# Attention tail: each group's value matmuls for all key tiles issued in one burst in the last two steps of each attention layer

## The diff under test

The condition under which a step uses the single-place form takes in the last two steps of a layer and what follows them (the step base+32 issues the last group of the last sequence).

```diff
     VALUES_AT = {x: (t,) for t, x in enumerate(at["values"])}
     ONE_BURST = {at["values"][-2]: tuple(range(KT))}
-    bursts = lambda s: ONE_BURST if isinstance(s, int) and s < base + 2 else VALUES_AT
+    bursts = lambda s: ONE_BURST if isinstance(s, int) and (s < base + 2 or s >= base + NB - 2) else VALUES_AT
```

## What the kernel has to compute

```python
q, k, v = heads(x @ Wq.T), heads(x @ Wk.T), heads(x @ Wv.T)   # 16 heads of 8
attn = softmax(q @ k.T / sqrt(8))                              # 256 x 256, or 256 x 512 in the cross layer
x = x + merge(attn @ v)                                        # self-attention has an output matmul too
```

## Baseline

| | |
|---|---|
| median of 3 runs | 3998.08 us (3980.19 to 4007.1) |
| profiled execution: time, span | 4016.89 us, 4015.0 us |
| TensorE (PE) busy | 3756.2 us, 94% |
| VectorE (DVE) busy | 2971.7 us, 74% |
| ScalarE (ACT) busy | 2183.1 us, 54% |
| GpSimd (POOL) busy | 1544.1 us, 38% |
| value matmuls (line 1109) | 8192 instructions, 659.4 us busy, mean 398 ns |
| exponentials (line 1204) | 2048 instructions, 1155.4 us busy, mean 597 ns |
| granted TensorE clock, mean | 0.947 of full speed |

### Its profile

How to read it: one execution, slowest core, us unless ns; L and a number is a source line. 1 busy time by engine, 2 the same in 40 slices (tenths; PEclk the granted TensorE clock), 3 DMA queues, 4 the chain that set the end, 5 groups by cost and what they waited for, 6 DMA issues and landing times.

```text
span 4015.0 us, 94371 instructions
## 1 busy us (share of the span) xinstructions
PE 3756.2 (94%) x28272; PEld 2542.4 (63%) x28272; DVE 2971.7 (74%) x7803; ACT 2183.1 (54%) x4713; POOL 1544.1 (38%) x2997
## 2 busy tenths in 40 slices
PE   6999999799997999998999799999879999999998
PEld 4777777698884656556888655555563444444438
DVE  3777777588876888865888677788548888888855
ACT  4666666333322666664333156666643777777775
POOL 2344344365444555533444444444252122112106
PEclk8999999799996999988999889999986999999999
DMA  4111111122214444431222244444111111111101
GB/s 128 54 42 53 53 42 53 43 78 81 84 64 89 90 93 93 89 67 54 85 84 82 68 94 89 92 95 97 22 25 40 33 34 29 33 34 32 31 9 42
DMA packets 129908, 251.06 MB, mean 63 GB/s; under 512 B 25333, under 2 KB 105117, under 8 KB 105501
## 3 DMA queue, kind: packets, MB, share of 16 engines
q1 hardware_dynamic: 125380, 245.77, 23.8%
q10 hardware_dynamic: 4288, 2.24, 0.2%
HBM read 208.75 MB, written 39.19 MB: 62 GB/s over the span
## 4 chain that ended last, share of the span: by engine, by line
PE 57%; DMA 13%; DVE 4%; issue 3%; SPq 1%; ACT 1%; POOL 1%; DVEq 0%; ACTq 0%; POOLq 0%
PE bank L642 12%; PE bank L1109 10%; DMA bounce_m<-arena 9%; PE bank L1094 9%; PE bank L1077 6%; PE bank L653 6%; PE bank L1080 3%; DMA arena<-bounce_m 2%; PE bank L1154 2%; DVE arena L1274 1%; PE bank L1173 1%; DMA bounce<-arena 1%; SPq L1392 1%; PE bank L228 1%; PE bank L1142 1%
## 5 line engine op out<-in xcount | busy, mean ns | idle before, releaser
L1204 ACT ACTIVATE arena<-bank 128x512 f32<-128x512 f32 x2048 | 1155.4, 597 | 631.5 <-PE bank L1094 604.8
L1276 DVE TENSOR_REDUCE arena<-bank 128x2 f32<-128x512 f32 x1024 | 683.4, 681 | 254.5 <-PE bank L1080 238.9
L1094 PE MATMUL bank<-arena 75*128 75x256 bf16 x4096 | 798.7, 277 | 45.8 <-DMA arena<-bounce_m 39.6
L1274 DVE TENSOR_REDUCE arena<-bank 128x1 f32<-128x512 f32 x1024 | 663.8, 686 | 158.4 <-PE bank L1077 149.5
L1109 PE MATMUL bank<-arena 128*32 128x256 f32 x8192 | 659.4, 398 | 3.3 <-ACT arena L1212 2.8
L642 PE MATMUL bank<-arena,w 128*128 128x256 f32 x2304 | 567.2, 386 | 5.5 <-POOL arena L813 4.1
L1094 PEld LDWEIGHTS bank<-arena 75*128 75x128 bf16 x4096 | 387.7, 99 | 265.5 <-ACT arena L1204 59.1
L193 POOL TENSOR_TENSOR ln_rstd<-ln_var,neg_half 128x2 f32<-128x2 f32 x256 | 179.3, 700 | 800.3 <-DVE ln_var L188 796.9
L696 ACT ACTIVATE arena<-bank 128x512 f32<-128x512 f32 (+1 forms) x320 | 177.9, 556 | 564.1 <-PE bank L642 529.4
L642 PEld LDWEIGHTS bank<-arena,w 128*128 128x128 f32 x2304 | 416.1, 192 | 62.0 <-issue 7.9
L1080 PE MATMUL bank<-arena 72*128 72x256 bf16 x2048 | 416.6, 290 | 34.0 <-DMA arena<-bounce 27.9
(11 more groups left out here) (159 smaller groups left out, 5841.0 us busy)
## 6 DMA issues: line engine op xcount, KB each, us to landing
arena<-bounce_s SPq DMA_DIRECT2D x64, 1024.0 KB, 4.7
arena<-bounce SPq DMA_DIRECT2D x288, 192.0 KB
arena<-bounce SPq DMA_DIRECT2D x576, 64.0 KB
arena<-bounce_f SPq DMA_DIRECT2D x32, 1024.0 KB, 4.6
bounce<-arena SPq DMA_DIRECT2D x160, 192.0 KB, 2.1
x_res<-L_attn_a_x SPq DMA_DIRECT2D x4, 1024.0 KB, 9.8
out<-x_res SPq DMA_DIRECT2D x32, 128.0 KB, 1.7
bounce_m<-arena SPq DMA_DIRECT2D x96, 24.0 KB, 7.8
```

The lines of the kernel that those rows point to most:

```text
L1094: x = nc.tensor.matmul(bank[ST + (h * UH + m) % 2][:, t * T:(t + 1) * T], kk, qs[0:STACK + M_ROWS, u4, h, :], start=True, stop=True)
L1204: nc.scalar.activation(weights[:, w0:w0 + 2, :].rearrange("p t q -> p (t q)"), bank[ST + (h * UH + m) % 2][:, :], ACT.Exp).then_inc(exp_do ...
L1274: o = nc.vector.tensor_reduce(e.a_max[:, u, h * J + m:h * J + m + 1], src[:, :], X, ALU.max)
L1276: o = nc.vector.tensor_reduce(e.a_max[:, u, h * J:(h + 1) * J], src[:, :].rearrange("p (t k) -> p t k", k=T), X, ALU.max)
```

## On the chip

The kernel needs nearly the same time, 0.37% more.

The changed kernel took 4011.88 us (median of 20 runs, 3988.28 to 4046.0) against 3998.93 us (median of 20, 3980.19 to 4018.97). The ratio is 1.0037, 95% interval 1.0021 to 1.0053: slower by about a third of a per cent. The two profiled executions differ the other way, 4015.55 us with a span of 4013.7 against 4016.89 with 4015.0, so the whole span of one profile can't carry the comparison. From the end of the rotary tail to the start of the plain tail, where both kernels have the same code, the changed kernel's profile took 1009.6 us against 1021.5: the scatter of the other stages is about as large as the effect. The tails can carry it.

A forecast was written before the change was run, and what follows sets the result against it. The prediction took ScalarE, fed through only two score banks, as the nearest limit in the tails of the three attention layers. It added 5 us (cross) and 9 us (self-attention) to 3998 us for 4012 us, range 3988 to 4030 us.

The forecast's parts named there:

- The cross layer, predicted +5 us: Cross-layer tail: 1.6 us ScalarE idle behind a burst instead of 0.95 adds 0.65 us a group, times 8 groups, 5 us.
- nothing in the edit asks for it to fall in a long stretch: Granted clock: a change of over 1% would need it to fall in a long stretch; slower by over 1% got 0.04.
- The self-attention layers, predicted +4.4 us each: Self-attention tails: each group of about 2.9 us grows by 0.55 us, times 8 groups and two layers, 9 us.
- The estimate of 0.75 us idle behind a burst: Self-attention tails: ScalarE idles 0.75 us behind a two-tile burst of 1.07 us, against 0.2 us idle a group before.
- the two score banks: Tails: only two banks feed ScalarE, about 1.1 us of exponentials, which a burst of 1.93 us outlasts.
- The strongest rival, 3990 us: Tails: TensorE is the true limit and joined pieces give back 8 us in all, 3990 us; no separate chance given.

## Afterwards

### Why the prediction was right, and which of its terms were not

The prediction was slower by 14 us, 4012 us; 4011.88 us was measured, ratio 1.0037. The closeness is luck: of its two terms one was almost three times too large, and a loss that it left out made up for it.

**Main cause.** The change acts in the tail of each attention layer, from its last maximum to its last copy of group sums: 26.6 us in a self-attention layer and 47.8 us in the cross layer before, 28.2 and 58.0 us after. There ScalarE's exponentials wait for scores of TensorE, which come through two banks, and TensorE waits for ScalarE to free a bank. A joined burst of value matmuls keeps TensorE from the next score for longer than the exponentials ahead last. ScalarE idles 1.59 us or more behind a burst of 1.93 us (cross layer) and 0.60 us behind one of 1.07 us (self-attention), where it idled about 0.30 and 0.17 us behind a single piece. Right after that TensorE waits for ScalarE again, 0.47 us in the cross layer, so it does not make the loss up. Undoing it layer by layer showed where the time goes: with bursts in the self-attention layers alone their tails took 28.2 us against 26.6 and the cross tail 47.9 against 47.8. Doubling the score banks took the cross tail from 58.0 to 47.1 us with the bursts in place, at a clock of 0.93 against 0.88; less the two slow bursts that is about 44 us, an estimate, against 52.9 us for bursts with two banks at full clock.

**The cross layer, predicted +5 us.** The prediction multiplied the extra idle time of ScalarE behind a burst by eight groups. The mechanism and the size hold at full clock: with unread matmuls put into TensorE's waits the clock stayed at 1.00 and the tail took 52.9 us, 5.1 more than before. What the step lacked is the granted clock. The prediction said only that nothing in the edit asks for it to fall in a long stretch; in the changed kernel it was 0.88 in this tail, and four of nine bursts took 3.0 to 3.6 us at the half level, for another 5.1 us. With the bursts in the cross layer alone it was 0.74 and the tail 64.8 us. The three kernels with bursts of four tiles and nothing in the waits stood at 0.88, 0.74 and 0.93 in the cross tail; the four with spread pieces or bursts of two tiles, and the one with unread matmuls in the waits, at 1.00. Two things speak for TensorE's waits between scores as what brings the fall: the clock stayed when they were filled, in one execution, and in the changed kernel every fall came in the scores ahead of a burst. It isn't settled: with bursts of two tiles TensorE was busy 42.1 of 49.6 us, a smaller share than with bursts of four tiles and four banks (42.0 of 47.1 us), and yet the clock stayed.

**The self-attention layers, predicted +4.4 us each, measured +1.6 us each.** This is the step that was mis-sized, by a factor of almost three. The estimate of 0.75 us idle behind a burst was near (0.60, and 0.86 where transposes of the layer's output came ahead of the next scores), but the growth of a group was 0.3 us (2.82 to 3.11) and not 0.55. In three groups of the rotary tail, ScalarE was busy 7.71 of 8.39 us before and 7.35 of 9.35 after: idle time a group grew from 0.23 to 0.67 us, 0.44 rather than 0.55, and busy time shrank by 0.12 us, since exponentials that follow one another without a gap overlap (0.60 us for one, 1.09 for two). The prediction took busy time for a constant. And the last group ends sooner: ScalarE's final wait is 1.27 us against 2.09, 0.8 us given back, which the prediction had put at nothing.

**The wait was named too simply.** The prediction put all of it on the two score banks. In the self-attention tails at full clock four score banks in place of two changed nothing (28.2 us with bursts, 26.6 with spread pieces). The timeline with four banks shows TensorE waiting 0.62 us ahead of a burst there for ScalarE's copy of the group before out of the single value bank. No run had a second value bank, so that this wait is the whole reason is not shown.

**The sum.** 5 + 9 = 14 us was predicted; 10.2 + 3.2 = 13.4 us was measured in the tails, two errors of about 5 us that cancelled, in one execution of each kernel. By the same tails an execution at full clock in the cross tail would be about 8 us slower. The interval of the ratio, 0.21 to 0.53 per cent, is 8 to 21 us and does not tell how often the clock falls.

**The strongest rival, 3990 us.** It took TensorE's 9.5 to 9.8 busy us of 10 in the tails for the limit, so that the time saved by joining pieces, 8 us in all, would come off the kernel's. The joining did save: TensorE's busy time in the self-attention tail fell from 24.61 to 24.08 us. But busy time was no floor: with four score banks and the pieces left spread, the same matmuls of the cross tail took 41.3 us, with TensorE busy 40.45 us against 44.19 before. The Trainium skill, page "Trainium Kernel Development and Optimization", section "Performance Expectations", warns that matmul busy time tells little of how close a kernel is to the hardware's limit, because matmuls are pipelined; these two figures agree. Switching has a price nonetheless: 0.21 and 0.41 us of weight-load idle stand before and behind each piece in the cross tail of the kernel before. The Trainium skill, page "TensorEngine Tiling (Array Packing)", section "Key Properties", says that changing the tiling mode drains TensorE, and these gaps agree with it. Removing three of four of them buys less than the idle time that it makes for ScalarE.

Left open: what exactly makes the clock fall; how often it falls in the cross tail, since each kernel's tail was seen in one execution; and why the whole-kernel ratios of the experiments (1.001 with the bursts in the cross layer only, 0.9998 with those in the self-attention layers only, with intervals of about 0.25 per cent to each side) stay lower than the change's own 1.0037. They are too wide to confirm the split; the tails carry it.

### What to carry to other kernels

When one engine feeds another through a few buffers, the longest uninterrupted piece of other work on the feeder has to fit into what the buffers hold, less the latency both ways. Here two banks held about 1.1 us of exponentials, and a join lost each time it was tried: 49.6 us with bursts of 1.07 us and 52.9 us with bursts of 1.93 us, against 47.8 us with pieces of 0.64 us, at full clock. No run here has a join that paid. In a stage in which other work has ended, its buffers are free: lending two of the maxima's banks to the scores took the cross tail from 47.8 to 41.3 us with the pieces left spread, and the kernel's ratio was 0.9963 (0.9939 to 0.9986). The 6.5 us are 0.16 per cent, just inside that interval; the rest of the ratio shows in no tail. Before adding depth, look which wait ends last: in the self-attention tails the same four score banks bought nothing.

### What the runs showed of the hardware that was not expected

The granted clock can fall to its half level inside a stage in which TensorE is over 80 per cent busy by the profile: in the changed cross tail, after 2 us with 1.55 us busy, the clock went from 0.99 to 0.50 and a burst of 1.93 us took 3.57. It can also stay there under full load: with the bursts in the cross layer only, it fell near 1780 us, after TensorE had been busy 0.92 of 4.00 us, and stood at 0.50 from 1785 to 1810 us with TensorE busy in all 25.00 us. The Trainium skill, page "TensorE: Matmul & The Clock Gate", section "Part 1: The HAM clock gate", has the throttled state as the default that activity releases; the cross tail with unread matmuls in TensorE's waits, at 1.00, is in line with it, and those 25 us at 0.50 show that the release can be late.

The time of unchanged code also differs from one set of runs to another: the kernel before had a median of 3998.93 us in the runs beside the change and 4028.21 in another, 0.7 per cent, twice the effect studied here. What makes the difference is not known, so a kernel is compared only with runs beside it.
